# Measurement as three products in split words, its weights and the sums of the interaction weights made in the first encoder phase, output weights resident, a ring of six

### Which function is being tuned?

```python
attn_r = out_r @ Wo_r.T + bo_r                       # output projection
attn_i = out_i @ Wo_i.T + bo_i
R = einsum('bnd,ned->bne', attn_r, int_Wr) - einsum('bnd,ned->bne', attn_i, int_Wi)   # interaction
I = einsum('bnd,ned->bne', attn_r, int_Wi) + einsum('bnd,ned->bne', attn_i, int_Wr)
...
phase = arctan2(Ii * Rj - Ri * Ij, Ri * Rj + Ii * Ij)
f = cos(phase) * strength[..., None]
sup_r = einsum('bijd,bjd->bd', f, R)
sup_i = einsum('bijd,bjd->bd', f, I)
...                                                  # both divided by their common norm
mr = sup_r @ meas_Mr.T - sup_i @ meas_Mi.T           # measurement
mi = sup_r @ meas_Mi.T + sup_i @ meas_Mr.T
amp = sqrt(mr ** 2 + mi ** 2)
z = gelu(ln(amp @ post_W.T + post_b))
h = relu(concat([z, r_x]) @ W_top1 + b_top1)
y = relu(h @ W_top2 + b_top2) @ W_top3
```

### What does the change do?

Measurement: with A = sup_r·Mr, B = sup_i·Mi and C = (sup_r + sup_i)·(Mr + Mi), it takes mr = A − B and mi = C − A − B, each product in three products of words. The words of the measurement weights and of their sum, the words of the output weights, and the four sums of interaction weights are made in ten jobs, in units 2 to 11 of the first encoder phase, from DRAM to DRAM; that phase is unrolled. The output weights are loaded once and stay in four buffers of their own, the ring has six buffers and brings the sums as units of their own, and the orders of PE, ACT, DVE and of the loads in the blend are new. Cut to its core:

```diff
-RING = 8
+RING = 6
+SUM_JOBS = [(N, 0), (N, 1)] + [(n, h) for n in range(N) for h in range(2)]
+SPLIT_JOBS = [("wo", a, h) for a in range(2) for h in range(2)] + [("wmeas", a, h) for a in range(3) for h in range(2)]
+EARLY_JOBS = len(SUM_JOBS)
+EARLY_STEP = 2
...
+    early_split = same.enter_context(nc.sbuf_tensor("early_split", [P, 2, 3072], F32))
+    early_sum = same.enter_context(nc.sbuf_tensor("early_sum", [P, 2, 3072], F32))
 h_hi = sb("h_hi", [P, KT, HALF], F32R)
 h_lo = sb("h_lo", [P, KT, HALF], F32R)
...
                 body(i, e, i == 0, False)
         return
-    straight = 2 if ph is PHASES[-1] else 0
+    straight = 2 if ph is PHASES[-1] else pairs - 1 if ph is PHASES[0] else 0
     for e in range(2):
         body(0, e, True, False)
-    with eng.Fori(1, pairs - straight) as i:
-        for e in range(2):
-            body(i, e, False, False)
+    if pairs - straight > 1:
+        with eng.Fori(1, pairs - straight) as i:
+            for e in range(2):
+                body(i, e, False, False)
     for i in range(pairs - straight, pairs):
         for e in range(2):
-            body(i, e, False, i == pairs - 1)
+            body(i, e, False, ph is PHASES[-1] and i == pairs - 1)
 def slab(t, i):
...
+def split_at(k):
+    at = early_split[:, k % 2, :]
+    return at[:, 0:1024], at[:, 1024:2048], at[:, 2048:3072], at[:, 1024:3072]
+def sum_at(k):
+    at = early_sum[:, k % 2, :]
+    return at[:, 0:1024], at[:, 1024:2048], at[:, 2048:3072]
+def early(ph, i, e):
+    k = 2 * i + e - EARLY_STEP if ph is PHASES[0] else -1
+    return k if 0 <= k < EARLY_JOBS else None
+def half_of(unit, h):
+    return dram["wf"][unit, :, 1024 * h:1024 * h + 1024]
+def load_early(sp, k):
+    n, h = SUM_JOBS[k]
+    for part in range(2):
+        sp.dma_start(sum_at(k)[part], half_of(INT + 2 * n + part if n < N else MEAS + part, h))\
+          .then_inc(sum_loaded[k % 2], 16)
+    name, a, h = SPLIT_JOBS[k]
+    if (name, a) == ("wmeas", 2):
+        sp.wait_ge(sum_stored[h], 16)
+        src = dram["wsum"][N, :, 1024 * h:1024 * h + 1024]
+    else:
+        src = half_of((WO if name == "wo" else MEAS) + a, h)
+    sp.dma_start(split_at(k)[0], src).then_inc(pre_loaded[k % 2], 16)
+def store_early(sp, k):
+    n, h = SUM_JOBS[k]
+    sp.wait_ge(sum_made, k + 1)
+    sp.dma_start(dram["wsum"][n, :, 1024 * h:1024 * h + 1024], sum_at(k)[2]).then_inc(sum_stored[k % 2], 16)
+    name, a, h = SPLIT_JOBS[k]
+    sp.wait_ge(pre_lo, k + 1)
...
+    store_early(sp, early(ph, i - 1, e))
+if early(ph, i, e) is not None:
+    load_early(sp, early(ph, i, e))
 if ph is PHASES[-1] and not (isinstance(i, int) and i in (0, QKV_UNITS + 1)):
...
             sp.dma_start(att["w_qk"][:, 1 - q, :], dram["wqkv"][0, 1 - q])\
               .then_inc(loaded["w_qk"][1 - q], 16)
+    sp.dma_start(common["ids"][:, :, :], dram["ids"]).then_inc(loaded["ids"], 16)
+    for slot in range(2):
+        sp.wait_ge(stored[slot], 16 * (STORES - 1))
     for h in range(2, EARLY_QK):
         sp.dma_start(att["w_qk"][:, h, :], dram["wqkv"][h // 2, h % 2])\
           .then_inc(loaded["w_qk"][h], 16)
-    sp.dma_start(common["ids"][:, :, :], dram["ids"]).then_inc(loaded["ids"], 16)
 if ph.get("load_x"):
     sp.wait_ge(xl_ready, 2 * i + (KT + e))
...
     act.wait_ge(stat_done, 2 * i + c)
     act.activation(sq_bank[:, :], dev[:, :], ACT.Square).then_inc(sq_ready, 1)
+    if early(ph, i, e) is not None:
+        k = early(ph, i, e)
+        act.wait_ge(pre_loaded[k % 2], 16 * (k // 2 + 1))
+        if k >= 2:
+            act.wait_ge(pre_stored[k % 2], 16 * (k // 2))
+        act.copy(split_at(k)[1].bitcast(F32R), split_at(k)[0]).then_inc(pre_hi, 1)
 else:
...
         dve.wait_ge(sq_ready, 2 * i + (c + 1))
         dve.tensor_tensor(lane_sq[:, :], lane_sq[:, :], sq_bank[:, :], ALU.add).then_inc(stat_done, 1)
+        if early(ph, i, e) is not None:
+            k = early(ph, i, e)
+            dve.wait_ge(sum_loaded[k % 2], 32 * (k // 2 + 1))
+            if k >= 2:
+                dve.wait_ge(sum_stored[k % 2], 16 * (k // 2))
+            dve.tensor_tensor(sum_at(k)[2], sum_at(k)[0], sum_at(k)[1], ALU.add).then_inc(sum_made, 1)
+            dve.wait_ge(pre_hi, k + 1)
+            dve.tensor_tensor(split_at(k)[2].bitcast(F32R), split_at(k)[0], split_at(k)[1], ALU.subtract)\
+               .then_inc(pre_lo, 1)
 steps(dve, ph, step)
...
 def blend_units(i):
     inter, tail = i < NT, 2 <= i < NT + 2
+    def meas(k):
+        return [("meas", k, e) for e in range(2)] if tail else []
     out = []
     if inter:
-        out += [("o", 0, 0), ("o", 0, 1), ("wo", 0, 0), ("wo", 0, 1)]
-    if tail:
-        out += [("meas", 0, 0), ("meas", 1, 0)]
+        out += [("o", 0, 0), ("o", 0, 1)]
+    out += meas(0) + meas(1)
     if inter:
-        out += [("o", 1, 0), ("o", 1, 1), ("wo", 1, 0), ("wo", 1, 1)]
+        out += [("o", 1, 0), ("o", 1, 1)]
+    out += meas(2)
+    if inter:
+        out += [("int", 0, 0), ("int", 1, 0), ("int", 0, 1), ("sum", 0, 0), ("int", 1, 1)]
     if tail:
         out += [("post", 0, 0)]
     if inter:
-        out += [("int", 0, 0), ("int", 1, 0), ("int", 0, 1), ("int", 1, 1), ("int", 2, 0), ("int", 2, 1)]
+        out += [("sum", 1, 0), ("int", 2, 0), ("sum", 2, 0), ("int", 2, 1)]
     if tail:
         out += [("topz", 0, 0)]
     if inter:
-        out += [("int", 3, 0), ("int", 3, 1)]
+        out += [("int", 3, 0), ("sum", 3, 0), ("int", 3, 1)]
     if tail:
...
-    return [(S["meas_done"], 2 * (i - 2) + a + 1)]
-if kind in ("o", "wo"):
-    return [(S["o_done"], 8 * i + 4 * (a + 1))]
-if kind == "int":
-    return [(S["ws_ready"], N * i + a + 1), (S["int_done"], N * i + a + 1)]
+    return [(S["meas_done"], 3 * (i - 2) + a + 1)]
+if kind == "o":
+    return [(S["o_done"], 8 * i + 4 * (a + 1)) if b else (S["o_half"], 2 * i + a + 1)]
+if kind in ("int", "sum"):
+    return [(S["int_c" if kind == "sum" else ("int_a", "int_done")[b]], N * i + a + 1)]
 return [(S[{"post": "post_done", "topz": "topz_done", "top2": "top2_done"}[kind]], i - 1)]
...
+def load_wo(part, e):
+    sp.dma_start(wo[part][e][:, :], dram["wo"][part, e]).then_inc(wo_loaded[part][e], 16)
...
+    sp.dma_start(ring_r[:, slot, :], dram["wmeas"][a, b]).then_inc(ring_loaded[slot], 16)
+elif kind == "sum":
+    sp.dma_start(ring_f[:, slot, :], dram["wsum"][a]).then_inc(ring_loaded[slot], 16)
 else:
-    unit = {"int": INT + 2 * a + b, "meas": MEAS + a, "post": POST, "topz": TOPZ, "top2": TOP2W}[kind]
+    unit = {"int": INT + 2 * a + b, "post": POST, "topz": TOPZ, "top2": TOP2W}[kind]
     size = DT * TOP2 if kind == "top2" else UNIT
     sp.dma_start(ring_f[:, slot, 0:size], dram["wf"][unit, :, 0:size]).then_inc(ring_loaded[slot], 16)
-if (kind, a) == ("meas", 1):
+if (kind, a, b) == ("meas", 1, 1):
...
 if t:
     store_o(t - 1, 6)
 if t + 1 < NT:
...
+for k in range(4, RING):
     load_unit(k)
-store_o(NT - 1, 0)
-store_o(NT - 1, 1)
-load_unit(16)
...
+    load_wo(1, e)
+units = iter(range(RING, len(BLEND)))
+for k, then in enumerate((1, 1, 1, 2, 4, 1, 1, 1)):
+    for _ in range(then):
+        load_unit(next(units))
+    store_o(NT - 1, k)
 for z in range(2):
     sp.wait_ge(o_stored[z], 16 * 4 * NT)
 sp.dma_start(rows[:, :], dram["rows"]).then_inc(S["rows_loaded"], 16)
...
+def sup_high(t, part):
     act.wait_ge(S["sup_transposed"], t + 1)
     if t:
-        act.wait_ge(S["meas_done"], 2 * t)
-    act.copy(sup_t[:, 0].rearrange("p k c -> p (k c)"), bank[6][:, :]).then_inc(S["sup_t_ready"], 1)
-    act.copy(sup_t[:, 1].rearrange("p k c -> p (k c)"), bank[7][:, :]).then_inc(S["sup_t_ready"], 1)
-    act.mul(sup_t[:, 2].rearrange("p k c -> p (k c)"), bank[7][:, :], -1.0).then_inc(S["sup_t_ready"], 1)
-def tail_squares(t):
-    act.wait_ge(S["meas_done"], 2 * t + 2)
+        act.wait_ge(S["meas_done"], 3 * t)
+    act.copy(sup_t[:, part].rearrange("p k c -> p (k c)"), bank[6 + part][:, :])\
+       .then_inc(S["sup_t_ready"], 1)
+    if part == 0:
+        if t:
+            act.wait_ge(S["h1_transposed"], t)
+        act.copy(tb[:, :], bank[6][:, :]).then_inc(S["sup_re"], 1)
+def sup_sum_high(t):
+    act.wait_ge(S["sup_sum"], t + 1)
+    act.copy(sup_t[:, 2].rearrange("p k c -> p (k c)"), tb[:, :]).then_inc(S["sup_sum_t"], 1)
...
         act.wait_ge(S["y_done"], t)
-    act.activation(ta[:, :], bank[4][:, :], ACT.Square).then_inc(S["meas_sq"], 1)
-    act.activation(tb[:, :], bank[5][:, :], ACT.Square).then_inc(S["meas_sq"], 1)
+    act.copy(ta[:, :], bank[4][:, :]).then_inc(S["meas_re"], 1)
+def tail_squares(t):
+    act.wait_ge(S["meas_parts"], t + 1)
+    act.activation(tb[:, :], tb[:, :], ACT.Square).then_inc(S["meas_sq"], 1)
+    act.activation(ta[:, :], ta[:, :], ACT.Square).then_inc(S["meas_sq"], 1)
 def tail_amplitude(t):
...
-def weight_sum(i, n):
-    g = N * i + n
-    at = [ring_at(i, "int", n, j) for j in range(2)]
-    for slot, value in at:
-        dve.wait_ge(ring_loaded[slot], value)
-    if g >= 2:
-        dve.wait_ge(S["int_c"], g - 1)
```

(270 more changed lines are left out.)

172 lines of the change are left out of this document (51 added, 121 removed).

### Where does the old version spend its time?

How to read it: one execution, slowest core, us unless ns; L and a number is a source line. 1 busy time by engine, 2 the same in 40 slices (tenths; PEclk the granted TensorE clock), 3 DMA queues, 4 the chain that set the end, 5 groups by cost and what they waited for, 6 DMA issues and landing times.

```text
span 2982.7 us, 33457 instructions
## 1 busy us (share of the span) xinstructions
PE 2890.9 (97%) x11760; PEld 2183.7 (73%) x11760; DVE 1843.1 (62%) x2575; ACT 1152.1 (39%) x1774; POOL 96.2 (3%) x65
## 2 busy tenths in 40 slices
PE   8999999999999999999989999999999999999985
PEld 7878878888888888877868888888875455555542
DVE  5455633355533554443426777787777898888894
ACT  4334423244323443244335555545542232233322
POOL 0000000000000000000030000000001100000000
PEclk9999999999999999999999999999999999999998
DMA  4222235532344224437883322222258656666541
GB/s 170 95 74 99 98 118 153 175 117 89 116 148 141 99 95 123 148 113 237 284 331 121 109 72 89 105 101 97 95 210 327 238 230 249 257 260 248 226 179 39
DMA packets 159745, 467.85 MB, mean 157 GB/s; under 512 B 11296, under 2 KB 76960, under 8 KB 118048
## 3 DMA queue, kind: packets, MB, share of 16 engines
q1 hardware_dynamic: 89888, 430.84, 39.9%
q10 hardware_dynamic: 68736, 35.66, 4.0%
q0 software_dynamic: 1024, 0.07, 0.1%
HBM read 380.54 MB, written 85.99 MB: 156 GB/s over the span
## 4 chain that ended last, share of the span: by engine, by line
PE 86%; DVE 5%; DMA 4%; ACT 3%; issue 1%; SPq 0%; ACTq 0%; DVEq 0%
PE bank L651 44%; PE bank L1588 16%; PE bank L1519 10%; PE bank L1535 6%; PE bank L1610 5%; PE bank L1548 4%; DMA w_raw<-w2r 2%; ACT k_st L920 1%; DMA s<-stage 1%; PE bank L1562 1%; DVE w_lo L508 1%; PE bank L1490 1%; DVE rstd L536 0%; ACT w_hi L379 0%; DMA raw<-x 0%
## 5 line engine op out<-in xcount | busy, mean ns | idle before, releaser
L508 DVE TENSOR_TENSOR w_lo<-w_raw,w_hi 128x512 fp32r<-128x512 f32 x544 | 371.3, 690 | 751.4 <-ACT w_hi L379 750.5
L379 ACT CAST w_hi<-w_raw 128x512 fp32r<-128x512 f32 x544 | 331.4, 617 | 426.4 <-PE bank L651 226.8
L651 PE MATMUL bank<-x_hi,w_hi 128*128 128x512 f32 x1024 | 402.0, 393 | 12.8 <-DVE w_lo L508 12.6
L651 PE MATMUL bank<-h_hi,w_hi 128*128 128x512 f32 x1024 | 402.8, 393 | 6.3 <-ACT stage L450 3.7
L651 PE MATMUL bank<-x_hi,w_lo 128*128 128x512 f32 x1024 | 400.6, 391 | 0.0
L651 PE MATMUL bank<-x_lo,w_hi 128*128 128x512 f32 x1024 | 400.5, 391 | 0.0
L651 PE MATMUL bank<-h_hi,w_lo 128*128 128x512 f32 x1024 | 399.0, 390 | 0.0
L651 PE MATMUL bank<-h_lo,w_hi 128*128 128x512 f32 x1024 | 399.0, 390 | 0.0
L1519 PE MATMUL bank<-s_in,w_qk 128*128 128x512 f32 x1536 | 371.3, 397 | 12.4 <-DVE stage L592 12.4
L1519 PEld LDWEIGHTS bank<-s_in,w_qk 128*128 128x128 f32 x1536 | 287.8, 189 | 71.7 <-DVE stage L592 12.8
L651 PEld LDWEIGHTS bank<-x_hi,w_hi 128*128 128x128 f32 x1024 | 193.6, 189 | 54.7 <-issue 8.8
(11 more groups left out here) (157 smaller groups left out, 3511.3 us busy)
## 6 DMA issues: line engine op xcount, KB each, us to landing
ring_f<-wf SPq DMA_DIRECT2D x96, 1024.0 KB, 7.3
w_raw<-w1i SPq DMA_DIRECT2D x32, 1024.0 KB, 4.9
w_raw<-w2r SPq DMA_DIRECT2D x32, 1024.0 KB, 5.6
s<-stage ACTq DMA_DIRECT2D x128, 256.0 KB, 4.5
w_raw<-w2i SPq DMA_DIRECT2D x32, 1024.0 KB, 6.0
s_in<-s SPq DMA_DIRECT2D x32, 1024.0 KB, 7.6
o<-o_stage SPq DMA_DIRECT2D x64, 512.0 KB, 2.9
ring_r<-o SPq DMA_DIRECT2D x32, 1024.0 KB, 7.8
```

What stands on the lines that cost most here:

```text
L379: act.copy(w_hi[:, q, :], w_raw[:, slot, q * QC:(q + 1) * QC]).then_inc(wh_ready, 1)
L508: dve.tensor_tensor(w_lo[:, q, :], w_raw[:, slot, q * QC:(q + 1) * QC], w_hi[:, q, :], ALU.subtract).then_inc(wl_ready, 1)
L651: mm = pe.matmul(out, a_, b_, start=(kt == 0 and k == 0), stop=(kt == KT - 1 and k == 2))
```

### How fast was the old version?

| what | value |
|---|---|
| median of three runs | 2983.9 us |
| the profiled execution's own time | 2984.51 us |
| its span | 2982.7 us |
| TensorE matmul (PE), busy | 2890.9 us, 97% |
| VectorE (DVE), busy | 1843.1 us, 62% |
| ScalarE (ACT), busy | 1152.1 us, 39% |
| HBM read and written | 380.54 and 85.99 MB, 156 GB/s over the span |
| chain that ended last | PE 86%, DVE 5%, DMA 4%, ACT 3% |

### What was expected?

TensorE was taken to set the blend's pace, so only its time counts there. The sum was 2983.9 − 48 + 6 + 6 − 3 + 3 = about 2948 us, between 2930 and 2972 us.

### Faster or slower?

The edit saved 1.0% of the run time.

The kernel takes 2952.12 us (median of four runs, 2950.39 to 2955.07) against 2983.93 us before: a ratio of 0.9895, 95% interval 0.9882 to 0.9909. That is 31.8 us less. The profiled execution took 2955.07 us with a span of 2953.3 us, 29.4 us less than the 2982.7 us of before.

The account below looks back on a forecast made before the run.

Parts of the forecast that it names:

- The measurement, −6.0 us a tile, 48 us in all: Blend tile: 32 records in 13.98 us become 36 word matmuls in 8.0 us, saving 48 us over eight tiles.
- VectorE doesn't become the limit: Blend tile: VectorE loses four sums of 2.29 us, gains seven operations of about 0.69 us, 4.3 us less.
- The ring of six costs a few us (+3): Blend weight loads: 24.5 MB a tile wants about 325 GB/s; six buffers should hold, with stalls adding 3 us.
- The last two tails, 6 us less between them: Last two iterations: TensorE isn't full, a longer chain half eats the 6 us saving; 6 us of gain lost in all.
- The first encoder phase with its ten jobs, +6 us: First encoder phase: a job adds 3.1 MB, making about 393 GB/s, at the limit; 6 us lost over ten units.
- The strongest way to the other side: Encoders and blend: jobs starve weight loads 4 us a unit, ring stalls 3 us per tile; about 2995 us; slower 0.09.
- The seam and the sums' waits, −3 us: Attention start and weight-sum waits: removing the splits and those waits gives a few us, entered as −3 us.

### Why was the prediction right?

It gave 2948 us (2930 to 2972) and the kernel takes 2952.12 us. The main cause is the one named: in the blend TensorE sets the pace, and the measurement takes less of it. With the measurement alone put back to four f32 products the kernel took 2984.02 us, as much as before (2983.93 us), and one tile took 87.51 us, against 81.92 us with the change and 87.59 us before. The rest of the change nets nothing there: by that kernel's trace 14.2 us less at the seam between encoders and attention, against 2.5 us more in the first half of the encoders, 5.0 us at the start of the blend and 8.0 us in the last two tails. Not every step was right: two terms missed, one by 17 us (the last tails) and one by 13 us (the seam), in opposite ways, so that 2948 lies so close to 2952.12 us is in part luck.

- **The measurement, −6.0 us a tile, 48 us in all.** Measured 13.73 to 8.16 us of TensorE, −5.57 us. The steady tile lost 5.67 us. Of the six iterations in which it counts in full, five are 26.5 us shorter, where five such tiles would be 28.4: the first of them begins after a wait of 2.53 us, and its first 48 matmuls took 12.80 us against 10.90 us later, with a granted clock of 0.50 (1.2 GHz) from 2350 to 2352 us. The eighth is 6.5 us shorter, of which 0.87 us is a transposition that moved ahead of it. The prediction's 0.437 us a record was that of the last tail; in the loop the 36 word matmuls took 0.227 us each and the 32 f32 records 0.429 us, so a whole f32 matmul, two records, costs 3.8 word matmuls. The Trainium skill, page "FP8 and Floating Point Precision", section TensorE Precision Notes, counts true FP32 as four passes through the array; the measured 3.8 is near that. By that count the measurement goes from 16 passes to 9, a share of 0.56, by estimate; measured are 8.16 of 13.73 us, 0.59.
- **VectorE doesn't become the limit.** Right: 70.12 us of an 82 us tile, with TensorE busy in all 82.
- **The ring of six costs a few us (+3).** It cost none in the steady part: 318 GB/s at a share of 0.86, and no wait for a load in the chain. The prediction took the tile before for some 82 us and reckoned with 325 GB/s at 76 us; it lasted 87.59 us, and 81.92 us after.
- **The last two tails, 6 us less between them.** This step failed. From the end of the last interaction product to the end they take 114.3 us, against 103.4 us before: +10.9 us. The added copies and subtractions were counted; that VectorE, not TensorE, carries the first of these tails was not drawn out. There the amplitude came later in the new order, and VectorE then waited 4.10 us for the dense layer, where it hadn't waited before. From the end of that last product to the mean of the first dense layer it is 34.9 us before and 44.9 us after; with the measurement put back and the new orders kept it is still 41.3 us. So 6.4 of the 10.0 us remain without the added operations, and the other 3.6 us go with them. The last 0.9 us of the 10.9 are lost behind that point, although the last tail's measurement took 10.04 us there and not 13.98. That the order of VectorE's work causes the 6.4 us is read from the traces and not shown by a run: moving the measurement's sums alone ahead of the pair cosines gained 1.2 us, within the spread; the sum of squares, which the amplitude needs next, stayed behind them.
- **The first encoder phase with its ten jobs, +6 us.** Measured +3.3 us in the profiled execution, and between −2.5 and +2.5 us in three other kernels with the same jobs: about half of what was reckoned at most, and not told from zero. From 60 to 140 us DMA ran at a share of 1.00 and 378 GB/s, so the ten jobs do fill it; TensorE made 349 matmuls in these 80 us, against 355 before, and until 225 us it waited five times for weights, 15.6 us in all, against three times and 12.6 us. The strongest way to the other side, weight loads starved by 4 us a unit, didn't come about.
- **The seam and the sums' waits, −3 us.** Mis-sized: the seam gave −15.6 us, while the start of the blend took +5.0 us. Before, TensorE waited 12.4 us at the seam, because a 256 KB store stood behind bulk loads for 16.73 us and held the buffer of the last evacuations (the copies that free TensorE's banks). The first 48 matmuls after that wait took 13.99 us and the next 48 took 10.89 us; the granted clock was 0.50 (1.2 GHz) from 1540 to 1548 us, after TensorE had stood still. Wait and slow matmuls are 15.5 of the 15.6 us. With the four deferred loads put back the kernel took 2971.41 us and that wait was 14.6 us. With the deferral alone, in the kernel before, it took 2982.71 us: the wait moved to the output weights' splitting, 11.27 us. With the deferral, and with the splitting moved into the first encoder phase, no wait is left there. The chain of before showed "DMA s<-stage 1%", which holds this wait, and the prediction read past it.
- **The start of the blend.** The first transposition of the last attention tile now stands after 24 matmuls of the output projection and not after 60, and TensorE waited 3.4 us there for VectorE's part of that tile; before, it didn't wait there. The rest of the 5.0 us was not taken apart.

### What carries over to other kernels?

Where TensorE is busy in all of a steady loop, count its passes: fewer and cheaper products come off the loop one for one, here 5.57 us of matmuls and 5.67 us of tile. Count the same change apart in the loop's last iterations, where another engine carries the chain and added small operations, and by the traces a new order too, cost instead of giving. At a seam, look for small stores that hold a buffer while bulk loads are issued, and follow the wait one step further before deferring the loads: removing one of two waits in a row gave nothing here.

### What did the runs show that was not expected?

An edit worth nothing alone was worth much with the rest of the change: deferring four loads took the kernel before from 2983.93 to 2982.71 us, while undoing the deferral took the kernel after from 2952.12 to 2971.41 us. Without it the seam had a wait of 14.6 us, with it alone one of 11.27 us, with it and without the splitting none. And ten jobs at a DMA share of 1.00 cost the encoders 3.3 us at most, with 349 matmuls made in 80 us where there had been 355.

The stores were issued by ScalarE's queue and the loads by SyncE's, and yet the stores waited: with the deferral undone, 20.14 us for 256 KB while DMA moved 415 GB/s, where the median of all such stores before was 4.5 us. The Trainium skill, page "DMA: Bandwidth & Descriptors", section Issuing engines are not separate DMA queues, says that transfers of all issuing engines run interleaved on the same 16 DMA engines; that a store behind another queue's loads took so long agrees with it.
